# Gated cross-attention in fp32: the last batch in two column halves, its norm split, its two stores from two queues

**Profiler page.** One profiled execution on the slowest core, in us unless ns is written; L12 is line 12 of the kernel. 1 busy time (PEld: TensorE's weight loads), 2 busy tenths in 40 slices (PEclk: granted clock), 3 DMA queues, 4 the chain that ended last, 5 costly groups with the idle time before them and its releaser, 6 DMA issues.

```text
span 276.3 us, 3781 instructions
## 1 busy us (share of the span) xinstructions
PE 267.2 (97%) x1284; PEld 220.2 (80%) x1284; DVE 203.9 (74%) x339; ACT 122.2 (44%) x280; POOL 38.2 (14%) x78
## 2 busy tenths in 40 slices
PE   8899999999999999999999999999999999999990
PEld 2588888888888888888888888888888888888880
DVE  2798869796697929897497947989297964868344
ACT  3769345435173434543374432734354341534121
POOL 1036511110011110201111110101101101111211
PEclk9999999999999999999999999999999999999997
DMA  5999831308222380406513191314313060112012
GB/s 170 350 406 410 355 133 43 114 13 337 108 67 85 98 356 5 151 2 238 219 38 116 38 372 45 114 38 155 148 38 114 0 228 0 42 38 76 35 43 76
DMA packets 13502, 37.41 MB, mean 135 GB/s; under 512 B 1328, under 2 KB 4144, under 8 KB 11568
## 3 DMA queue, kind: packets, MB, share of 16 engines
q1 hardware_dynamic: 13488, 37.23, 36.1%
HBM read 28.84 MB, written 8.39 MB: 135 GB/s over the span
## 4 chain that ended last, share of the span: by engine, by line
PE 92%; DMA 2%; SPq 2%; DVE 1%; ACT 1%; issue 0%; DVEq 0%; POOL 0%; ACTq 0%; POOLq 0%
PE ps_gate L566 16%; PE ps_gate L568 16%; PE ps_gate L567 16%; PE ps_ctx L566 6%; PE ps_ctx L567 6%; PE ps_ctx L568 6%; PE ps L572 6%; PE ps L573 6%; PE ps L566 5%; PE ps L568 5%; PE ps L567 5%; DMA mt_raw<-mem_t_dram 2%; PE ps L609 1%; SPq L194 1%; SPq L193 1%; DVE mt L388 0%
## 5 line engine op out<-in xcount | busy, mean ns | idle before, releaser
L566 PE MATMUL ps_gate<-wx_hi,xt_hi 128*128 128x512 f32 x128 | 50.9, 397 | 0.0
L568 PE MATMUL ps_gate<-wx_hi,xt_lo 128*128 128x512 f32 x128 | 50.1, 392 | 0.0
L567 PE MATMUL ps_gate<-wx_lo,xt_hi 128*128 128x512 f32 x128 | 49.9, 390 | 0.0
L448 DVE TENSOR_TENSOR row<-ps_gate,bias 128x512 f32<-128x512 f32 x32 | 22.1, 690 | 34.2 <-PE ps_gate L568 33.7
L313 ACT ACTIVATE row<-row 128x512 f32<-128x512 f32 x32 | 20.3, 634 | 56.2 <-DVE row L448 55.7
L251 POOL TENSOR_TENSOR safe_sq<-mean_sq,eps 128x1 f32<-128x1 f32 x32 | 9.3, 290 | 212.3 <-ACT squares L307 212.3
L568 PEld LDWEIGHTS ps_gate<-wx_hi,xt_lo 128*128 128x128 f32 x128 | 24.0, 188 | 5.4
L566 PEld LDWEIGHTS ps_gate<-wx_hi,xt_hi 128*128 128x128 f32 x128 | 24.1, 188 | 4.3
L567 PEld LDWEIGHTS ps_gate<-wx_lo,xt_hi 128*128 128x128 f32 x128 | 24.1, 188 | 4.3
L455 DVE SCALAR_TENSOR_TENSOR row<-row,ps_ctx 128x512 f32<-128x512 f32 x32 | 22.0, 686 | 5.7 <-ACT row L313 4.3
L566 PE MATMUL ps<-xt_hi,w_hi 128*128 128x512 f32 x64 | 25.4, 396 | 0.7 <-DVE xt_lo L388 0.7
(11 more groups left out here) (71 smaller groups left out, 519.8 us busy)
## 6 DMA issues: line engine op xcount, KB each, us to landing
x_rows<-x_dram SPq DMA_DIRECT2D x8, 1024.0 KB, 4.9
out_dram<-result SPq DMA_DIRECT2D x31, 256.0 KB, 2.0
xt_raw<-x_t_dram SPq DMA_DIRECT2D x7, 1024.0 KB, 7.0
mt_raw<-mem_t_dram SPq DMA_DIRECT2D x8, 512.0 KB, 6.4
m_raw<-mem_dram SPq DMA_DIRECT2D x8, 512.0 KB, 3.2
xt_raw<-x_t_dram SPq DMA_DIRECT2D x4, 256.0 KB, 4.4
result<-w_gate_t_dram SPq DMA_DIRECT2D x4, 256.0 KB, 5.6
wx_raw<-w_gate_t_dram SPq DMA_DIRECT2D x4, 256.0 KB, 7.1
```

Of the source, the lines that this page charges most:

```text
L448: dve.tensor_tensor(row[:, b % 2], ps_gate[b % 2][:, :], bias[:, :], ALU.add).then_inc(z_done, 1)
L566: pe.matmul(dst, left[0], right[0], start=first, stop=False)
L567: pe.matmul(dst, left[0], right[1], start=False, stop=False)
L568: return pe.matmul(dst, left[1], right[0], start=False, stop=end)
```

**Old kernel.**

- median of 3 runs: 279.06 us (278.64 to 279.57)
- span of the profiled execution: 276.3 us
- mean granted TensorE clock: 0.994
- TensorE busy: 267.2 us (97%)
- VectorE busy: 203.9 us (74%)
- ScalarE busy: 122.2 us (44%)
- GpSimd busy: 38.2 us (14%)
- last product ends: 269.92 us
- last result half ends: 274.00 us

**Task.**

```python
memory_proj = jnp.einsum('bme,de->bmd', memory, W_mem)
scores = jnp.einsum('bnd,bmd->bnm', hidden_states, memory_proj) / jnp.sqrt(jnp.float32(D))
attn = jax.nn.softmax(scores, axis=-1)
memory_context = jnp.einsum('bnm,bmd->bnd', attn, memory_proj)
gate_input = jnp.concatenate([hidden_states, memory_context], axis=-1)
gate = jax.nn.sigmoid(jnp.einsum('bnf,df->bnd', gate_input, W_gate) + b_gate)
fused = hidden_states + gate * memory_context
var = jnp.mean(jnp.square(fused), axis=-1, keepdims=True)
return fused * jax.lax.rsqrt(var + 1e-6) * norm_w
```

**Modification.** For the last batch alone, the gate and the context are each made in two halves of 256 columns, each half in a PSUM bank of its own (the second halves in two banks that the attention stages no longer use). Bias, tanh, weighing, fusing and squaring follow by halves. VectorE multiplies each fused half with the norm weight before the root is there, adds eps to the first half's mean square, adds the second half's, and GpSimd only takes the power; then VectorE multiplies each half with that value. The first half is stored from SyncE's queue and the second from ScalarE's. GpSimd's loop ends one group earlier, with the last group written out.

```diff
+        last_gate, last_ctx = [ps_gate[1], ps[0]], [ps_ctx[1], ps[1]]
...
@@ sync
-            for h, cols in enumerate(HALVES):
-                sp.wait_ge(out_done, B + h)
-                sp.dma_start(out[NG - 1][:, GB - 1, cols], result[:, GB - 1, cols]).then_inc(stored[GB - 1], 16)
+            sp.wait_ge(out_done, B)
+            sp.dma_start(out[NG - 1][:, GB - 1, HALVES[0]], result[:, GB - 1, HALVES[0]]).then_inc(stored[GB - 1], 16)
...
@@ gpsimd
-            with pool.Fori(0, NG, 1) as g:
+            with pool.Fori(0, NG - 1, 1) as g:
                 for b in range(GB):
...
+                    root(g, b)
+            for b in range(GB - 1):
+                root(NG - 1, b)
+            pool.wait_ge(last_sq_done, 1)
+            pool.tensor_tensor(last_inv[:, :], last_sq[:, :], power[:, :], ALU.pow).then_inc(last_rms_done, 1)
...
@@ scalar
+            def tanh_half(h, cols):
+                act.wait_ge(z_done, B + h)
+                act.activation(row[:, 1, cols], row[:, 1, cols], ACT.Tanh, scale=0.5).then_inc(tanh_done, 1)
+
+            def square_half(h, cols):
+                act.wait_ge(fused_done, B + h)
+                act.activation(squares[:, 1, cols], row[:, 1, cols], ACT.Square, scale=SCALE,
+                               accum_out=half_sq[:, h:h + 1]).then_inc(sq_done, 1)
...
-            square(NG - 1, GB - 1)
+            for h, cols in enumerate(HALVES):
+                tanh_half(h, cols)
+            for h, cols in enumerate(HALVES):
+                square_half(h, cols)
+            act.wait_ge(out_done, B + 1)
+            act.dma_start(out[NG - 1][:, GB - 1, HALVES[1]], result[:, GB - 1, HALVES[1]]).then_inc(stored[GB - 1], 16)
...
@@ vector
+            def last_batch():
+
+                b = GB - 1
+                dve.wait_ge(out_done, B - 2)
+                for h, cols in enumerate(HALVES):
+                    dve.wait_ge(gate_made, B + h)
+                    dve.tensor_tensor(row[:, 1, cols], last_gate[h][:, cols], bias[:, cols], ALU.add).then_inc(z_done, 1)
+                    if h == 0:
+                        finish(NG - 1, GB - 2)
+                for h, cols in enumerate(HALVES):
+                    dve.wait_ge(tanh_done, B + h)
+                    dve.wait_ge(ctx_made, B + h)
+                    dve.scalar_tensor_tensor(out=row[:, 1, cols], in0=row[:, 1, cols], scalar=1.0,
+                                             in1=last_ctx[h][:, cols], op0=ALU.add, op1=ALU.mult).then_inc(u_done, 1)
+                    dve.wait_ge(u_done, B + h)
+                    dve.scalar_tensor_tensor(out=row[:, 1, cols], in0=row[:, 1, cols], scalar=0.5,
+                                             in1=x_rows[:, 1, b, cols], op0=ALU.mult, op1=ALU.add).then_inc(fused_done, 1)
+                dve.wait_ge(stored[b], 16 * (NG - 1))
+                for h, cols in enumerate(HALVES):
+                    dve.wait_ge(fused_done, B + h)
+                    dve.tensor_tensor(result[:, b, cols], row[:, 1, cols], gain[:, cols], ALU.mult).then_inc(scaled_done, 1)
+                    if h == 0:
+                        dve.wait_ge(sq_done, B)
+                        dve.tensor_scalar(half_eps[:, :], half_sq[:, 0:1], EPS, None, ALU.add).then_inc(half_eps_done, 1)
+                dve.wait_ge(sq_done, B + 1)
+                dve.wait_ge(half_eps_done, 1)
+                dve.tensor_tensor(last_sq[:, :], half_eps[:, :], half_sq[:, 1:2], ALU.add).then_inc(last_sq_done, 1)
+                dve.wait_ge(last_rms_done, 1)
+                dve.wait_ge(scaled_done, 2)
+                for cols in HALVES:
+                    dve.tensor_scalar(result[:, b, cols], result[:, b, cols], last_inv[:, :], None,
+                                      ALU.mult).then_inc(out_done, 1)
...
-            fuse(NG - 1, GB - 1, 1, NG // 2)
-            finish(NG - 1, GB - 2)
-            for cols in HALVES:
-                finish(NG - 1, GB - 1, cols=cols)
...
@@ tensor
+            def last_batch(p):
+                b, n = GB - 1, B - 1
+                pe.wait_ge(z_done, n - 1)
+                pe.wait_ge(a_lo_done, n + 1)
+                for h, cols in enumerate(HALVES):
+                    for c in range(DC):
+                        product(last_gate[h][:, cols], (xt_hi[:, p, b, c], xt_lo[:, p, b, c]),
+                                (wx_hi[:, c, cols], wx_lo[:, c, cols]), c == 0, False)
+                    for k in range(EC):
+                        made = product(last_gate[h][:, cols], (a_hi[:, b, k], a_lo[:, b, k]),
+                                       (wa_hi[:, k, cols], wa_lo[:, k, cols]), False, k == EC - 1)
+                    made.then_inc(gate_made, 1)
+                pe.wait_ge(u_done, n - 1)
+                for h, cols in enumerate(HALVES):
+                    for k in range(EC):
+                        made = product(last_ctx[h][:, cols], (a_hi[:, b, k], a_lo[:, b, k]),
+                                       (wt_hi[:, k, cols], wt_lo[:, k, cols]), k == 0, k == EC - 1)
+                    made.then_inc(ctx_made, 1)
```

More of the change, by code:

```diff
@@ L95, in gated_cross_attention @@
         inv_rms = sb("inv_rms", [P, GB])
+        half_sq, half_eps = sb("half_sq", [P, 2]), sb("half_eps", [P, 1])
+        last_sq, last_inv = sb("last_sq", [P, 1]), sb("last_inv", [P, 1])
         result = sb("result", [P, GB, D])
@@ L145, in gated_cross_attention @@
         rms_done, out_done = sem("rms_done"), sem("out_done")
+        scaled_done, half_eps_done = sem("scaled_done"), sem("half_eps_done")
+        last_sq_done, last_rms_done = sem("last_sq_done"), sem("last_rms_done")
         zeroed, constants, warm_ready = sem("zeroed"), sem("constants"), sem("warm_ready")
@@ L246, in _, with root @@
             pool.wait_ge(constants, 3)
-            with pool.Fori(0, NG, 1) as g:
-                for b in range(GB):
[L249 to L255, removed]
+            def root(g, b):
+                n = GB * g + b
+                pool.wait_ge(sq_done, n + 1)
+                pool.tensor_tensor(safe_sq[:, b:b + 1], mean_sq[:, b:b + 1], eps[:, :],
+                                   ALU.add).then_inc(safe_done, 1)
+                pool.wait_ge(safe_done, n + 1)
+                pool.tensor_tensor(inv_rms[:, b:b + 1], safe_sq[:, b:b + 1], power[:, :],
+                                   ALU.pow).then_inc(rms_done, 1)
+            with pool.Fori(0, NG - 1, 1) as g:
+                for b in range(GB):
+                    root(g, b)
[3 more added lines that the diff above has]
+            pool.tensor_tensor(last_inv[:, :], last_sq[:, :], power[:, :], ALU.pow).then_inc(last_rms_done, 1)
         @block.scalar
@@ L347, in slots @@
                 square(g, 2)
-                tanh(g, 3)
+                if not last:
+                    tanh(g, 3)
+            def tanh_half(h, cols):
[5 more added lines that the diff above has]
+                               accum_out=half_sq[:, h:h + 1]).then_inc(sq_done, 1)
             for c in range(DC):
@@ L463, in fuse, with finish @@
                                          op0=ALU.mult, op1=ALU.add).then_inc(fused_done, 1)
-            def finish(g, b, stores=True, cols=slice(0, D)):
+            def finish(g, b, stores=True):
                 dve.wait_ge(rms_done, GB * g + b + 1)
@@ L469, in finish @@
                     dve.wait_ge(stored[b], 16 * g)
-                dve.scalar_tensor_tensor(out=result[:, b, cols], in0=row[:, b % 2, cols], scalar=inv_rms[:, b:b + 1],
-                                         in1=gain[:, cols], op0=ALU.mult, op1=ALU.mult).then_inc(out_done, 1)
+                dve.scalar_tensor_tensor(out=result[:, b, :], in0=row[:, b % 2, :], scalar=inv_rms[:, b:b + 1],
+                                         in1=gain[:, :], op0=ALU.mult, op1=ALU.mult).then_inc(out_done, 1)
@@ L518, in slots @@
                 finish(g, 1, stores=not first)
-                if not last:
-                    split_at(g + 1)
+                if last:
+                    last_batch()
+                    return
+                split_at(g + 1)
                 add_bias(g, 3)
@@ L645, in context @@
                 last.then_inc(ctx_made, 1)
+            def last_batch(p):
[16 more added lines that the diff above has]
+                    made.then_inc(ctx_made, 1)
             def slots(g, p, first=False, last=False):
                 for b in range(GB):
+                    if b == 3 and last:
+                        last_batch(p)
+                        break
                     if b == 3 and not last:
```

**Forecast.** TensorE bounds the kernel up to the last batch, then VectorE the tail. Last result 0.3 to 0.5 us earlier, perhaps 0.1 from the second queue: 279.06 less about 0.5 gives 278.6 us, range 278.0 to 279.3.

**Outcome.** About level: a run takes 0.43% less time than it did.

| | before | after |
|---|---|---|
| median of 20 runs each | 279.00 us | 277.95 us |
| ratio, with 95% interval | | 0.9957 (0.9940 to 0.9973) |
| profiled execution: span | 276.3 us | 276.1 us |
| mean granted TensorE clock | 0.994 | 0.996 |

Faster by 1.05 us between the medians, 0.8 to 1.7 us by the interval. The forecast was 278.6 us, range 278.0 to 279.3, with no change over 0.3% as the likeliest case.

A forecast was written before the change was run, and what follows sets the result against it.

The forecast's parts named there:

- TensorE gains nothing from halves, and loses about 0.2 us: Last batch's gate and context products: 48 half products take about 5.75 us instead of 5.55, ending at about 270.1 us.
- The root is ready, and the last scaling starts, 0.3 us earlier: Behind the last products: VectorE's 2.0 us of operations bound the root; last scaling starts at about 272.8 instead of 273.12.
- the two added operations: VectorE's tail in the last batch: the two added scaling operations eat much of what halving wins; no separate size given.
- Two scaled halves take 0.7 to 0.9 us: VectorE's last scaling: two halves, 0.88 us before, take 0.7 to 0.9, the last ending at 273.5 to 273.7.
- a much faster scaling: VectorE's last operation: plain scaling by one value per partition runs much faster, giving about 278.1 us; chance of faster 0.26.
- A second queue may add 0.1 us: Last two stores: sending the second from ScalarE's queue may add 0.1 us gain, as the issues no longer follow one another.
- The change acts on the last 12 us only: Whole kernel: the part up to the last batch, bounded by TensorE, stays as it was; only the last 12 us change.
- The way to the other side: Last batch's end: costlier small VectorE operations and waits, ScalarE's first store late by over 1 us: 280.0 us; slower 0.07.

**Why the prediction was wrong.**

The forecast was 278.6 us (range 278.0 to 279.3), a gain of about 0.5 us, most likely too small to be told. Measured: 277.95 against 279.00 us, ratio 0.9957 (0.9940 to 0.9973), and 0.9956 (0.9928 to 0.9984) when it was repeated. The direction was right, the size less than half.

The main cause of the gain is the shorter chain of VectorE, ScalarE and GpSimd behind the last products, as the prediction had it. From the start of the last batch's first gate product to its last result half the kernel before takes 9.80 us and the changed one 9.03 us; to the last instruction (the last stretch) 12.11 and 11.37 us, and 11.37 when repeated. That is 0.73 us where the forecast had about 0.5. By itself it would have given 278.3 us, inside the range. What took the result out of it is a second part, that the forecast did not have: in the mean a run also has 0.23 us less beyond its span. In the repeat the means differ by 1.10 us: 0.84 within the span and 0.25 beyond.

Point by point:

- **TensorE gains nothing from halves, and loses about 0.2 us.** Right. 48 half products take 5.87 us where 24 whole ones took 5.72. The forecast's 5.75 and 5.55 us left out the duration of the last product; its own start and end give the 5.72.
- **The root is ready, and the last scaling starts, 0.3 us earlier.** Mis-sized: 0.51 us, from 8.92 to 8.41 us behind the first gate product. The prediction added four half-width operations at 0.42 us and two small ones to 2.0 us of VectorE, took a little off for overlap to 1.8, and took them for the bound. From the start of weighing the second half to the end of the last sum it is 1.67 us (270.82 to 272.49). Neighbours that do not depend on one another start 0.33 to 0.35 us apart although each is on record for 0.42, and a small one costs 0.07 us between two large ones (271.94 to 272.01), not 0.17. And behind the second half's fusing VectorE was not the bound alone: with its two products with the norm weight taken out, the last sum started at 7.59 instead of 7.60 us, having waited for ScalarE's second square, and VectorE was idle for 0.57 us. That the two added operations eat much of what halving wins was wrong: they cost nothing. With the halves but the old square and root the scaling started at 8.72 us, so halving bias to fuse gives 0.20 us, and squaring in halves with the eps and the sum on VectorE gives 0.31.
- **Two scaled halves take 0.7 to 0.9 us.** Mis-sized: 0.62 us in place of 0.88, in the changed kernel and in the kernel before with only this edited. The prediction named a much faster scaling as the way in which the gain would pass 0.3%; the scaling was 0.18 us faster than the middle of its range, about as much as the root's 0.2 us, and it took both, and the part beyond the span, to pass 0.3%. The page "VectorE: DVE Perf Modes" of the Trainium skill, section "Mode 2×_2P — use both read ports for one tensor", says that an fp32 operation with one source tensor, in SBUF, makes two results a cycle where one with two source tensors makes one. An estimate from that page's clock, 0.96 GHz: 256 elements in 0.13 instead of 0.27 us, so 0.27 us less for two halves. The 0.26 us of the trace agree.
- **A second queue may add 0.1 us.** Right: with both stores from SyncE's queue the changed kernel's stretch is 11.48 us, 0.1 longer. But queue and scaling depend on each other, which the prediction did not see. Put into the kernel before by itself, the second queue gave nothing (stretch 12.12 against 12.11 us), and the quicker scaling 0.02 us (12.08): one queue takes 0.81 us for two issues from the start of the first, which waits only for the first half, and 0.10 of the 0.26 us had been lost before, as the early products slowed GpSimd's root. With both, and batch 30 finished early, but whole products and a whole square, the last half was ready 0.25 us earlier and the stretch was 0.21 us shorter. The other 0.52 of the 0.77 us came with the halves.
- **The change acts on the last 12 us only.** Wrong, a term was missing. The device time less the span from first to last instruction is 2.04 us in the mean over 86 runs of the kernel before, with 33 above 2.0 us and the largest near 3.1. In five kernels with the last batch in halves it is 1.80 to 1.84 us, with 0 of 80 runs above 2.0. In four variants of the kernel before with whole products it is 1.90 to 2.10, with 17 of 48 above 2.0. I took for its cause that the change also finishes and stores batch 30, the last but one, 3.8 us earlier, and that fell: moved 2.1 us earlier in the kernel before it left 3 of 12 runs above 2.0 us, and moved back to the end in the changed kernel it brought none. What in the halved last batch does it, or in the longer program that comes with it, stays open; no trace shows time beyond the span.
- **The way to the other side**, a dear first store from ScalarE's queue, did not come: that store alone left the stretch at 12.12 us and the ratio at 1.0005 (0.9982 to 1.0028).

The result lies outside the range by 0.05 us, less than the scatter of the medians (the gain is 0.8 to 1.7 us by its interval), so on which side of the bound it fell is in part chance. That it came near the bound is not: both mis-sized terms fell on the same side, 0.2 us each, and the term beyond the span, which the range had no room for, added 0.23.

The ratios of the single parts, all within 0.3% of 1 and with intervals of as much to either side, tell little by themselves. The parts are told apart by the traces, one of each kernel, counted from one event just ahead of the change: there the chain to the last result half repeats to 0.01 us in the two traces of the changed kernel, while the start of the last batch lies anywhere from 264.20 to 267.20 us with the same work ahead of it.

**What to carry to other kernels.**

In a tail where the engines take turns, take what does not need the root (the norm weight) ahead of it, and leave behind it an operation with a single tensor source: here that gave 0.26 us at no cost, as the early products lay in VectorE's wait for ScalarE. Let them end before GpSimd starts: where they ran into its root, 0.10 us of the gain was lost. A quicker last operation pays in full only if the stores' issues can follow it, so look at the queue (0.81 us for two issues from one) before counting the gain. When costing a chain of short operations on one engine, take the starts of neighbours from the trace and not the durations, and look for the operation for which the next one really waits.

**What the runs showed of the hardware.**

VectorE slows GpSimd down even where GpSimd works on one column: the power took 0.55 us with VectorE idle (the kernels before and after), 0.61 us with VectorE's product of two SBUF tensors over its first fifth of a microsecond, and 0.99 us with 0.57 us of a whole-width operation on two SBUF tensors running beside it. In the middle of the kernel before it took 0.55 us beside 0.47 us of VectorE's bias, which reads PSUM and SBUF, while GpSimd's addition of eps, 0.19 us elsewhere, took 0.38 us beside a subtraction of two SBUF tensors (timeline of VectorE and GpSimd):

```profile
142.45 0.68 DVE L388 TENSOR_TENSOR xt_lo<-xt_raw,xt_hi 128x512 fp32r<-128x512 f32 x1
142.80 0.38 POOL L251 TENSOR_TENSOR safe_sq<-mean_sq,eps 128x1 f32<-128x1 f32 x1 [9.54 <-ACT squares L307]
143.05 0.68 DVE L448 TENSOR_TENSOR row<-ps_gate,bias 128x512 f32<-128x512 f32 x1
143.26 0.55 POOL L254 TENSOR_TENSOR inv_rms<-safe_sq,power 128x1 f32<-128x1 f32 x1
```

The page "Advanced Engine Details and Errata" of the Trainium skill, section "GPSIMD Details", says that GpSimd shares a read and a write interface with VectorE and that VectorE's instructions with two SBUF inputs conflict with it. The traces agree: the power slowed down beside two SBUF tensors and not beside one, and in the slowest case its last 0.42 us came behind the end of VectorE's operation.

The device time less the span from first to last instruction isn't a constant of the chip: 1.74 to 1.96 us in 80 runs of the kernels with a halved last batch, and above 2.0 us in 50 of 134 runs of those with a whole one, up to 3.2 us, though what they compute differs only in the last batch. Its cause stays open.
